# Reordering matrix products around three stage boundaries of a fused transformer kernel on 8 cores

### What does this kernel compute?

```python
x = x + _L0_xattn_ref(_layernorm(x), ctx_1024, pos, pos, Wq, Wkv, Wout, bout)   # rotary attention, 32 heads of 8
x = x + _L0_ffn_ref(_layernorm(x), ...)         # 8 experts (hidden 128..512), the best 2 gated, one shared, plus a core product
x = x + _L1_xattn_ref(_layernorm(x), ctx_1024, mask, Wq, Wk, Wv, Wo)            # 16 heads of 128, 8 key heads
x = x + _L1_ffn_ref(_layernorm(x), w_gating, w_linear)                          # gelu(x @ w0) * (x @ w1) @ w_linear, fp8 operands
```

```python
for e, (w1, b1, w2, b2) in enumerate(expert_params):
    hm = h * mask[..., e:e + 1]
    acc = acc + (_gelu(_gelu(hm) @ w1 + b1) @ w2 + b2)
```

### What was edited?

Five edits. (1) The load of the experts' second layer no longer waits for the load of `wq`. (2) Two idle products are put before the transpositions of the queries, two behind them; of the three ahead of the first scores one is left. (3) All of tops 4 and 5 go ahead of `turn_tops(0)`, and `turn("qt", 2)` goes behind the idle product; VectorE's order follows. (4) The core product of batch 1 goes from behind the fourth pair of hidden products to ahead of the first, and the banks of `w2` and `idle_t` are exchanged (0 and 4), `("qt", 0)` gets bank 7. (5) The gate and up products of block 1 of batch 0 go from turn 18 of the third layer's loop to behind its last projection, and the `warm` row has 6 products in place of 10.

```diff
-        ... ("kt", 1): [4], ("qt", 1): [5], ...
+        ... ("kt", 1): [4], ("qt", 0): [7], ("qt", 1): [5], ...
-        "w2": [5, 3, 1, 0], "idle_t": [4], "acc_t": [2],
+        "w2": [5, 3, 1, 4], "idle_t": [0], "acc_t": [2],
@@ sync
-            sp.wait_ge(sem("wq_loaded"), 16)
             load(t.moe[:, w2_at:], a["moe"][:, w2_at:], "w2_loaded")
@@ RopeAttention
-    IDLE_FIRST, IDLE_EACH = 3, 2
+    IDLE_QUERIES, IDLE_TOPS, IDLE_FIRST, IDLE_EACH = 2, 2, 1, 2
@@ RopeAttention.multiply
+        moe.idle(pe, self.IDLE_QUERIES)
         for g in range(2):
             self.turn(pe, "qt", g)
+        moe.idle(pe, self.IDLE_TOPS)
         ...
         for n in range(GUNITS, self.EARLY):
             self.tops(pe, n)
-            if n == GUNITS:
-                self.turn_tops(pe, 0)
-                self.turn(pe, "qt", 2)
+        self.turn_tops(pe, 0)
         moe.idle(pe, self.IDLE_FIRST)
+        self.turn(pe, "qt", 2)
@@ RopeAttention.vector
-        self.maxima(dve, GUNITS)
+        for n in range(GUNITS, self.EARLY):
+            self.maxima(dve, n)
         self.keep(dve, "q", 2)
-        for n in range(GUNITS + 1, self.EARLY):
-            self.maxima(dve, n)
@@ Experts.multiply
+        self.core(pe, 1)
         for p in range(self.PAIRS):
             self.hidden(pe, 1, p)
-            if p == self.CORE:
-                self.core(pe, 1)
@@ VisionAttention
-    EARLY_GATES = (16, 16, 18, 18)
+    EARLY_GATES = (16, 16)
@@ Gated
-    NORM_FILL = 10
+    NORM_FILL = 6
@@ Gated.multiply
+        for i in range(2, 2 * self.BLOCKS):
+            self.spread(pe, 0, *divmod(i, 2))
         warm(pe, t, self.NORM_FILL)
```

More of the change, by code:

```diff
@@ L185, in program @@
     t.ps = Banks(nc, es, ring=range(6), own={
-        ("warm", 0): [0],  "ct": [7], "kk": [2], "qq": [3], "v": [6], "xt": [4, 5], ("kt", 1): [4], ("qt", 1): [5], ("qt", 2): [0], ("qt", 3): [7], "kt": [0], "qt": [1],
+        ("warm", 0): [0],  "ct": [7], "kk": [2], "qq": [3], "v": [6], "xt": [4, 5], ("kt", 1): [4], ("qt", 0): [7], ("qt", 1): [5], ("qt", 2): [0], ("qt", 3): [7], "kt": [0], "qt": [1],
         "top": [2, 3], "score": [4, 5, 0], "mix": [6], "neg": [7], "at": [7], "proj": [7], "idle": [1], "k1": [2, 3], "v1": [1, 3],
         ("v1", 0): [2], ("v1", 1): [3], "xt1": [5], "h": [0], "router": [5], ("hid", 0): [4, 2, 3, 1], ("hid", 1): [4, 2, 0, 1], ("k1", 2): [1], ("k1", 3): [1],
-        "w2": [5, 3, 1, 0], "idle_t": [4], "acc_t": [2],
+        "w2": [5, 3, 1, 4], "idle_t": [0], "acc_t": [2],
         ("sum", "ffn", 0): [6], ("sum", "ffn", 1): [7],
@@ L993 @@
 class Experts:
-    PAIRS, CORE = -(-len(ORDER) // 2), 3
+    PAIRS = -(-len(ORDER) // 2)
     TANH, SECOND_GATES = 2, 2
```

### What did one profiled run look like?

The page is one execution under the profiler, slowest core; times in us unless marked ns, Lnnn a source line. Parts: engine busy times, 40 slices in busy tenths (PEclk is TensorE's granted clock), DMA queues, the critical chain, the costliest instruction groups (busy, mean ns, idle before and its releaser), DMA issues.

```text
span 143.6 us, 3004 instructions; the slowest of 8 cores (142.3 to 143.6 us)
## 1 busy us (share of the span) xinstructions
PE 130.5 (91%) x1018; PEld 112.6 (78%) x1018; DVE 103.8 (72%) x270; ACT 93.2 (65%) x260; POOL 52.8 (37%) x110
## 2 busy tenths in 40 slices
PE   0698799999989989999998999999999999999791
PEld 0686446777889579898997889999999999989670
DVE  6719695976945957968867378997797799814981
ACT  4673975676899968789231458866666566756351
POOL 5680669899437824490001121312211303300100
PEclk9999999999999999999999999999999999999999
DMA  4649999999999700000000000000000000000002
GB/s 112 148 111 299 257 297 316 312 320 285 320 315 329 306 0 0 0 5 0 0 0 0 7 0 2 0 0 5 0 0 0 5 0 0 0 9 0 0 0 73
DMA packets 2847, 13.75 MB, mean 96 GB/s; under 512 B 784, under 2 KB 1552, under 8 KB 2192
## 3 DMA queue, kind: packets, MB, share of 16 engines
q1 hardware_dynamic: 2416, 13.55, 30.8%
q10 hardware_dynamic: 416, 0.02, 0.2%
HBM read 13.30 MB, written 0.26 MB: 94 GB/s over the span
## 4 chain that ended last, share of the span: by engine, by line
PE 69%; DVE 11%; ACT 8%; issue 4%; POOL 4%; DMA 3%; SPq 0%; POOLq 0%; DVEq 0%; ACTq 0%
PE bank L1453 10%; PE bank L1491 10%; PE bank L1464 5%; PE bank L1482 5%; PE bank L1121 5%; PE bank L1104 4%; PE bank L596 4%; ACT hidden L1196 3%; PE bank L1038 3%; DMA ctx<-in_ctx 3%; PE bank L1473 2%; PE bank L1382 2%; PE bank L1395 2%; PE bank L574 2%; PE bank L1749 2%
## 5 line engine op out<-in xcount | busy, mean ns | idle before, releaser
L1566 POOL TENSOR_TENSOR vision_probs<-vision_probs,vision_den 128x256 f32<-128x256 f32 x16 | 9.8, 610 | 29.2 <-DVE vision_den L1593 29.2
L1453 PEld LDWEIGHTS bank<-xt,vis 128*128 128x128 f32 x128 | 16.6, 191 | 1.8 <-ACT queries L1514 0.8
L1453 PE MATMUL bank<-xt,vis 128*128 128x128 f32 x128 | 17.0, 276 | 0.0
L1491 PE MATMUL bank<-vis,vision_mixed_t 128*128 128x256 f32 x64 | 16.3, 379 | 0.0
L378 POOL TENSOR_TENSOR ln_rstd<-ln_var,minus_half 128x1 f32<-128x1 f32 x6 | 3.4, 572 | 29.0 <-DVE ln_var L364 29.0
L1527 ACT ACTIVATE vision_probs<-vision_scores,vision_top 128x129 f32<-128x129 f32 x32 | 12.5, 394 | 2.4 <-DVE vision_top L1588 2.4
L953 DVE TENSOR_REDUCE top<-bank 128x4 f32<-128x512 f32 x16 | 10.9, 688 | 3.6 <-PE bank L574 3.4
L1491 PEld LDWEIGHTS bank<-vis,vision_mixed_t 128*128 128x128 f32 x64 | 12.2, 190 | 1.6
L690 ACT ACTIVATE probs_hi<-bank 128x512 f16<-128x512 f32 x16 | 9.6, 599 | 5.0 <-PE bank L596 5.0
L1520 ACT ACTIVATE vision_mixed_t<-bank 128x256 f32<-128x256 f32 x16 | 6.1, 382 | 10.2 <-PE bank L1482 10.2
L1196 ACT ACTIVATE hidden<-bank,bias 128x128 f32<-128x128 f32 x42 | 11.5, 392 | 1.6 <-PE bank L1104 1.5
(11 more groups left out here) (206 smaller groups left out, 331.9 us busy)
## 6 DMA issues: line engine op xcount, KB each, us to landing
vis<-in_vis SPq DMA_DIRECT2D x1, 4096.0 KB, 30.6
gated_raw<-in_gated SPq DMA_DIRECT2D x1, 3072.0 KB, 14.8
moe<-in_moe SPq DMA_DIRECT2D x2, 1344.0 KB, 12.6
vis<-in_vis SPq DMA_DIRECT2D x1, 1024.0 KB, 11.8
front<-in_front SPq DMA_DIRECT2D x3, 256.0 KB, 5.4
moe<-in_moe SPq DMA_DIRECT2D x1, 520.0 KB, 13.6
rows<-in_rows SPq DMA_DIRECT2D x1, 388.0 KB, 17.7
x<-in_x SPq DMA_DIRECT2D x1, 256.0 KB, 2.8
```

Source lines behind the costliest of these rows:

```text
L1453: last = pe.matmul(o[:, r * P:(r + 1) * P], self.weight("wq", k * H1 + g * REP + r, P), self.xt[b][:, k * P:(k + 1) * P], start=k == 0, st ...
L1491: last = pe.matmul(o[:, 0:D], self.zt[s % self.NT][:, r * P:(r + 1) * P], self.weight("wo", g * REP + r, D), start=g == 0 and r == 0, stop ...
L1566: pool.tensor_tensor(p, p, self.den[:, s, :].unsqueeze(2).to_broadcast([P, REP, P]), ALU.mult).then_inc(sem("attention_ready"), 1)
```

### What were the times without the change?

| | before |
|---|---|
| time, median of 3 runs | 145.51 us (145.31 to 145.62) |
| the profiled execution's own time | 145.37 us |
| its span (slowest core; cores 142.3 to 143.6) | 143.6 us |
| TensorE busy | 130.5 us, 91% |
| VectorE, ScalarE, GpSimd busy | 103.8, 93.2, 52.8 us |
| chain that ended last, by engine | PE 69%, DVE 11%, ACT 8%, issue 4%, POOL 4%, DMA 3% |
| granted TensorE clock, all slices | 1.0 |

### What did the forecast say?

TensorE was taken to set the time at entry, experts and end, though not all its work lies on the path. 0.75 + 0.1 + 0.85 = 1.7 us off, so 145.51 becomes 143.8 us, range 142.9 to 144.9.

### Faster or slower?

The edit saved 1.2% of the run time.

The changed kernel takes 143.45 us (median; 143.30 to 143.49) against 145.41 us for the kernel before on the same chip (144.89 to 145.62). The medians differ by 1.96 us, where 1.7 us less was forecast. The ratio is 0.9877 with a 95% interval of 0.9856 to 0.9897, that is 1.2% less, or 1.5 to 2.1 us.

What follows compares the result with a forecast made beforehand.

Steps and rivals of the forecast that it cites:

- 0.75 us at the entry: First layer's start: four moved idle products fill two TensorE pauses; 0.9 of 1.4 us kept, less 0.15 us overrun.
- 0.1 us at the experts: Experts, batch 1: core product (0.87 us) leaves the chain but ScalarE waits; with the bank free sooner, 0.1 us gain.
- 0.85 us at the end: Last layer: 16 gate and up MATMULs (0.89 us) leave the path to the residual and last norm; counted 0.85 us.
- ScalarE got the gate block in time: End: ScalarE gets the gate block later against the end, but still before it is due.
- the way to the first scores: Entry: one tops product (0.40 us) and two of three idle products (0.53 us) leave this path, about 0.9 us gained.
- two idle products that leave the later turns: Entry: two more idle products leave the turns behind the first scores, 0.5 us.
- the idle products that overrun the first pause: Entry: moved products overrun the pause before the queries' transpositions by some 0.1 us; 0.15 us taken off for the overrun.
- later turns depend on VectorE and ScalarE: Behind the entry: later turns soon depend on these engines too, so only 0.9 of 1.4 us is kept.
- forecast to delay nothing: Entry: the earlier load stands behind wq in the same queue and should delay nothing that is waited for.
- The strongest way to a slower time: Early 1.3 MB load takes bandwidth from wkv and wq; their products start 2 us later: 146.6 us; chance of slower 0.05.
- the price of the core product ahead of the hidden products: Experts, batch 1: moving the 0.87 us core product ahead makes ScalarE wait for the first hidden product instead.
- With the bank that is free sooner I count 0.1 us: Experts, batch 1: a bank free sooner, with the moved core product, counted as 0.1 us gain.

### Why was the prediction right in sum, and where its terms were off?

The time lay in the forecast range: 1.7 us less were forecast, and the medians differ by 1.96. The forecast was a sum of three terms: 0.75 us at the entry (edits 1 to 3), 0.1 us at the experts (edit 4) and 0.85 us at the end (edit 5). The end and the entry held in kind and were too small, by 0.10 and 0.37 us; the experts' term had the wrong sign and was 0.22 us off. That they partly cancel is luck.

Times below are counted, where said, from the first product that transposes the keys, a mark near the start of the first layer. The cores reach it unevenly, and behind it they agree within 0.1 us.

**Main cause.** The kernel is faster because TensorE, which works through its products in a fixed order, no longer does work ahead of an awaited product that can stand elsewhere: some of it now fills pauses, some goes behind the awaited product. Two places carry it, in nearly equal parts. With the entry's edits alone (the early load, four idle products in the two pauses, tops 4 and 5 ahead of the transposed maxima with one idle product left there) the kernel took 144.23 us against 145.28 for the kernel before, and its first query product of the third layer came 1.12 us sooner, counted from the mark. With the end's edit alone (the gate and up products of block 1 behind the last projection, 6 warm products in place of 10) it took 144.16 us, and the stretch from that query product to the last residual of the third layer fell from 52.13 to 51.18 us, by 0.95. The experts' edit takes back 0.12. Together that is 1.95 us.

**The end: 0.85 forecast, 0.95 measured.** The step was that 16 gate and up MATMULs (0.89 us) leave the path and then fill the wait for the norm, with fewer warm products. That is what happened: TensorE idled 0.40 us in that wait, against 0.45 before. The 0.06 us on top are the product of attention and values behind them, which took 0.49 us in the chain where it followed these MATMULs and takes 0.43 now; no run separates that. ScalarE got the gate block in time, as forecast: from the residual to the last addition it takes 9.70 us before and 9.71 after.

**The entry: 0.75 forecast, 1.12 measured.** The mechanism was right, the size was not. The forecast counted 0.9 us for the way to the first scores and 0.5 us for two idle products that leave the later turns, kept 0.9 of these 1.4 us and took off 0.15 us for the idle products that overrun the first pause. All three were mis-sized. The first scores came 1.04 us sooner (9.39 us behind the mark against 10.43), because TensorE had also paused 0.19 and 0.16 us around the transposed maxima, and products stand there now. The overrun did not reach the path: the queries' transpositions started 0.06 us later, but the first tops 3.98 us behind the mark, against 3.99 before. And 1.12 us were kept, not 0.9. At the scores of the seventh unit TensorE was 1.23 us ahead (19.82 us against 21.05). It then waited 0.35 us for GpSimd's negated maxima, but had one idle product (0.27 us) fewer to do ahead of them than before, and 1.12 us were left behind both. With the new order at the first scores alone, without any idle product in the pauses, the kernel took 144.45 us and the stretch from the mark to the first query product fell by 0.73 us; the idle products in the pauses are worth the other 0.39.

**The limit behind it.** The forecast said that later turns depend on VectorE and ScalarE and gave no place. The 0.35 us wait for GpSimd looked like the loss. It was not the limit: with GpSimd's split of batch 1's values moved behind that place, the wait vanished and the third group's transposed maxima came 0.49 us sooner, but the first query product of the third layer did not (65.13 us behind the mark against 65.11; 143.51 us for the kernel). VectorE's operations kept their places within 0.02 us, and they hold the scores of the tenth unit at the same 24.04 us. One of them took 0.16 us longer beside the moved work, so up to that much of the wait may have had a price that this run hides. The Trainium skill, Perfetto Trace Analysis, Optimization Strategies, advises to optimize the engines that block the critical path when the matmul engine idles. The trace shows how strictly that path has to be taken: the engine named at a wait (GpSimd, 0.35 us) was not the one that set the pace behind it (VectorE).

**The load: forecast to delay nothing, and it delayed nothing that can be seen.** The cores reach the mark between 12.20 and 13.04 us in the changed kernel and between 11.54 and 12.96 before. The load of the context, which the first product waits for, landed 3.44 us after its issue with the early load and 3.32 without (medians over the eight kernels profiled, each kind between 2.9 and 4.2), a difference well inside the scatter. From the first context product to the mark it takes the same 5.4 us plus eight early products with either load, so nothing waited longer for the weights of the keys and queries. The strongest way to a slower time, 2 us lost by these two loads, did not occur. What the forecast did not say is that the early idle products need the early load: with it waiting as before, four of the eight cores stood at the first idle product for it, the slowest for 1.07 us, and the kernel took 144.07 us.

**The experts: 0.1 gain forecast, 0.12 loss measured.** The step that missed is the price of the core product ahead of the hidden products, which the forecast put at nothing: it had said that ScalarE would wait for the first hidden product, and set that against the 0.87 us that leave TensorE's chain. ScalarE idled 0.50 us there. Its tanh stands behind that wait, VectorE forms the gates and starts to gather behind the tanh, and TensorE then waits 0.33 us for the first gather. With the core product put back alone, the stretch from the mark to the third layer was 64.72 us in place of 65.11, 0.39 us shorter, and it was shorter on every core. The other step, "With the bank that is free sooner I count 0.1 us", was too small: the exchange of the banks brought 0.27 us, as the 0.21 us for which TensorE had waited for ScalarE in the second layer went away. In time the kernel with the core product put back, 143.21 us, and the changed one cannot be told apart.

### What carries over to other kernels?

Where one engine's fixed order sets the time, look for its pauses and for work ahead of an awaited product that is not awaited itself, and move the second into the first; read the gain at the product that is waited for, then follow it to the next place where another engine has the pace. Before you move work ahead of products that another engine is waiting for (here ScalarE), see what small thing in its queue others wait for. If cores start unevenly, measure stretches from a mark inside the kernel: here they told 0.1 us apart, where the 95% intervals of the times were some 0.3 us or more to either side.

### What did the runs show of the hardware?

**Small operations of VectorE beside GpSimd.** In the changed kernel, VectorE's operation on 128x8 numbers that computes half of the gate's weight took 0.70 us and the next one 0.65 us while GpSimd made two additions of 128x256 numbers (62.20 to 63.61 us). In the kernel before, they started ahead of these additions and took 0.25 and 0.23 us, and the two behind them, beside the additions, 0.57 and 0.66 us. Each slowed operation is about as long as one of the two additions (1.41 us together). With GpSimd's split of the values moved, VectorE's `att` on 128x128 numbers took 0.45 us beside one of its subtractions (34.21 to 34.90 us) and 0.29 without. The Trainium skill, SBUF — State Buffer, Who interferes with whom, says that GpSimd's ports are VectorE's second pair, and of VectorE's two-port modes that whoever issues first gets the pair for the whole instruction. The durations agree with that; no run separates it from another cause.

**Uneven starts.** The first keys' transposition begins anywhere from 11.22 to 13.51 us, over all cores and kernels profiled here. Two things make it up. One is when the load of the context lands: the first product on it starts between 4.30 and 5.53 us. The other is how fast the early products go: four products of 128x256 take 0.88 us on some cores and up to 1.72 us on others, twice as long, as at 1.2 GHz in place of 2.4, though the granted clock reads 1.00 on both. They stand behind a row of ten warm MATMULs that took 2.13 us on every one of these cores. The rest, 5.38 to 5.41 us, is the same on the 62 cores on which the chain reaches back that far. In one kernel (order at the first scores alone) the context load took 3.12 us on two cores; the four products took 0.88 and 1.65 us there, and the transpositions began at 11.49 and 12.39 us. What makes these products faster sooner on one core than on another stays open. Once started, the cores of one run mostly keep to 0.1 us over the next 65 us. It is the largest scatter in these times, and before and after the change the core that began last was the slowest.
